# Attention block with a 16-head bias by distance: a rearranged prologue in front of the head loop

## What was changed

The distances come from an iota on GpSimd instead of a DMA, and the parameters are loaded through ScalarE's queue, ahead of the identity and w_in; x is loaded in four DMAs one after the other. 1/sqrt(8) is multiplied into w_in's q columns on VectorE. The high and copied bias vectors are formed on ScalarE instead of VectorE. The first head's q no longer comes by DMA: TensorE multiplies `split` by a 0/1 matrix `pick`, which also gives zeros in the remaining rows, and ScalarE and VectorE copy the result to `qb[0]`. The first head's k is sent in two halves of the tokens, the first behind the first two batches, and the second part of the high half by ScalarE's queue. The scores' product takes 33 of 64 rows, so that rows 33 to 63 are no longer filled with zeros; the remaining fills of the first buffers move from GpSimd to VectorE. The third and fourth v follow the norms, batch 2 of q and k is stored in block one, and the flag is read into registers in block one.

```diff
+        def value_fills(p):
+
+            return [(vst[p][:, :, :], 0.0), (vst[p][:, :, HD:HD + 1], 1.0)]
+        later_fills = minus_rows(1) + value_fills(1) + [(rd[:, :], 1.0)]
+        LATER = len(later_fills)
+
+        def load_keys(eng, part, rows, half):
+
+            t = slice(half * 2 * S, (half + 1) * 2 * S)
+            for c in range(2):
+                for r in rows:
+                    eng.dma_start(kb[0][ROW * c + r:ROW * c + r + HD, t], split[0:HD, part, t]).then_inc(first_in, 16)
 
...
-                load_x(0)
-                with nc.allow_non_contiguous_dma(reason="336 parameters"):
-                    for dst, name in ((off, "offsets"), (shp, "sharpness"), (amp, "amplitudes")):
-                        eng.dma_start(dst[:, :], io[name].rearrange("h k -> (h k)")
-                                      .rearrange("(g p) -> p g", p=PP)).then_inc(par_in, 16)
-                load_x(1)
-                eng.dma_start(rel, bass.AP(tensor=io["c_rel"].tensor, offset=0,
-                                           ap=[[0, PP], [1, GN]])).then_inc(rel_in, 16)
+                for b in range(B):
+                    load_x(b)
...
-                load_x(2)
-                load_x(3)
                 eng.dma_start(ident2[:, :], io["c_ident2"]).then_inc(consts_in, 16)
...
                 store_qk(eng, 0, qk_out)
-                eng.wait_ge(gh_ready, 1)
+                eng.wait_ge(kh_ready, 2)
+                load_keys(eng, 2, (0, 8), 0)
+                eng.wait_ge(gh_ready, 2)
                 eng.wait_ge(gl_ready, 1)
                 for src, dst in ((gv, g_dram), (gvh, gh_dram), (gvl, gl_dram)):
                     eng.dma_start(dst.rearrange("h (c n) -> c h n", n=HALF), src[:, :]).then_inc(g_out, 16)
+                eng.wait_ge(kl_ready, 2)
+                load_keys(eng, 3, (16, 24), 0)
                 store_qk(eng, 1, qk_out)
-
-                eng.wait_ge(filled, FILLS0)
-                eng.wait_ge(m_out, 16)
-                load_maxima(eng, 0, 0, head_in[0])
                 eng.wait_ge(g_out, 16 * 3)
                 load_bias(eng, 0, 0, head_in[0])
                 load_bias_parts(eng, 0, 0, head_in[0])
-
-                for ready, part, dst, rows in ((qh_ready, 0, qb[0], (0, 16)), (ql_ready, 1, qb[0], (8, 24)),
-                                               (kh_ready, 2, kb[0], (0, 8)), (kl_ready, 3, kb[0], (16, 24))):
-                    eng.wait_ge(ready, B)
-                    for c in range(2):
-                        src = split[0:HD, part, :]
-                        if part < 2:
-                            src = src.rearrange("p (b c n) -> p c b n", c=2, n=HALF)[:, c]
-                        for r in rows:
-                            eng.dma_start(dst[ROW * c + r:ROW * c + r + HD, :], src).then_inc(first_in, 16)
+                store_qk(eng, 2, qk_out)
+                eng.wait_ge(kl_ready, B)
+                load_keys(eng, 3, (16, 24), 1)
+                eng.wait_ge(bg_ready, 1)
+                eng.dma_start(bg_dram.rearrange("(o a) c -> o a c", o=1), bg_parts[:, :, :]).then_inc(bg_out, 16)
+                eng.wait_ge(consts_in, 64)
+                eng.wait_ge(m_out, 16)
+                eng.wait_ge(flag_ready, 1)
+                flag_value["SP"] = eng.value_load(flag[0:1, 0:1], min_val=0, max_val=1)
...
+                eng.memset(zeros[:, :].bitcast(F32), 0.0).then_inc(filled, 1)
+                eng.iota(rel, pattern=[[1, GN]], base=1 - S, channel_multiplier=0,
+                         allow_small_or_imprecise_dtypes=True).then_inc(rel_in, 1)
+                eng.memset(minus_half[:, :], -0.5).then_inc(filled, 1)
+                eng.memset(ones_row[:, :], 1.0).then_inc(filled, 1)
+                eng.memset(bg_ones[:, :], 1.0).then_inc(filled, 1)
+                eng.memset(pick[:, :, :], 0.0).then_inc(pick_ready, 1)
+                eng.wait_ge(pick_ready, 1)
+                eng.wait_ge(ident_in, 16)
+                for i in range(2):
+                    for r in (0, 16):
+                        eng.tensor_copy(pick[:, i, r + HD * i:r + HD * i + HD], ident[:, 0:HD]).then_inc(pick_ready, 1)
...
-                fill(6)
-                inverse_std(0)
-                eng.wait_ge(rstd_ready, 2)
-                fill(1)
-                inverse_std(1)
-                eng.wait_ge(rstd_ready, 4)
-                fill(2)
-                inverse_std(2)
-                square(0, 0, qh_ready)
-                eng.wait_ge(rstd_ready, 6)
-                eng.wait_ge(sq_ready, 1)
-                fill(3)
-                square(0, 1, kh_ready)
-                inverse_std(3)
-                square(1, 0, qh_ready)
...
                 eng.sem_inc(g_stored, 16)
+                for b in range(B):
+                    inverse_std(b)
+                eng.wait_ge(xn_ready, B)
+                square(0, 0, qh_ready)
+                square(0, 1, kh_ready)
+                square(1, 0, qh_ready)
                 square(2, 0, qh_ready)
                 square(3, 0, qh_ready)
-                eng.wait_ge(v_copied, B)
-                copy_v(eng, 0, 0)
...
             def _(eng):
+                with nc.allow_non_contiguous_dma(reason="336 parameters"):
+                    for dst, name in ((off, "offsets"), (shp, "sharpness"), (amp, "amplitudes")):
+                        eng.dma_start(dst[:, :], io[name].rearrange("h k -> (h k)")
+                                      .rearrange("(g p) -> p g", p=PP)).then_inc(par_in, 16)
                 eng.dma_start(ident[:, :], io["c_ident"]).then_inc(ident_in, 16)
                 eng.dma_start(win[:, :], io["w_in"]).then_inc(win_in, 16)
+                eng.dma_start(bgate[:, :], io["b_gate"].rearrange("(a n) -> a n", a=1)).then_inc(bgate_in, 16)
+                eng.wait_ge(filled, 1)
+                eng.activation(small[:, 16:17], zeros[:, 0:1], ACT.Exp)
...
                 def turn(b):
                     eng.wait_ge(xnT_ready, b + 1)
-                    eng.activation(xT[:, cols(b)], banks(0, 2), ACT.Copy).then_inc(xT_ready, 1)
+                    eng.activation(xT[:, cols(b)], banks(6 * (b % 2), 2), ACT.Copy).then_inc(xT_ready, 1)
 
                 def q_high(b):
                     eng.wait_ge(q_ready, b + 1)
-                    eng.activation(split[:, 0, back(b)], banks(2, 2), ACT.Copy, scale=QSCALE).then_inc(qh_ready, 1)
+                    eng.activation(split[:, 0, back(b)], banks(2, 2), ACT.Copy).then_inc(qh_ready, 1)
...
+                def bias_copies(_):
+                    eng.wait_ge(gsum_ready, 1)
+                    eng.activation(gvh[:, :], ps[:, 0, :], ACT.Copy).then_inc(gh_ready, 1)
+                    eng.activation(gv[:, :], ps[:, 0, :], ACT.Copy).then_inc(gh_ready, 1)
+
+                def first_queries(b):
+                    eng.wait_ge(fq_ps, b + 1)
+                    eng.activation(qb[0][:, b * HALF:(b + 1) * HALF], ps[:, 4, :], ACT.Copy).then_inc(fq_ready, 1)
+
+                def high_keys(_):
+                    eng.wait_ge(kh_ready, B)
+                    load_keys(eng, 2, (0, 8), 1)
+
+                for step, n in ((square, 0), (square, 1), (square, 2), (gaussian, 0), (turn, 0), (gaussian, 1),
+                                (q_high, 0), (turn, 1), (k_high, 0), (q_high, 1), (turn, 2), (gaussian, 2),
+                                (v_copy, 0), (k_high, 1), (q_high, 2), (k_square, 1), (turn, 3), (bias_copies, 0),
+                                (k_high, 2), (q_high, 3), (k_square, 2), (k_high, 3), (k_square, 3), (v_copy, 1),
+                                (high_keys, 0), (v_copy, 2), (first_queries, 0), (first_queries, 1), (v_copy, 3)):
                     step(n)
-                v_copy(B - 1)
...
-                stats_of(0)
-                moments(0)
-
+                def first_queries(b):
+                    eng.wait_ge(fq_ps, b + 1)
+                    eng.tensor_copy(qb[0][:, b * HALF:(b + 1) * HALF], ps[:, 4, :]).then_inc(fq_ready, 1)
+
+                for dst, value in minus_rows(0):
+                    eng.memset(dst, value).then_inc(kb_filled, 1)
...
+                for n, (dst, value) in enumerate(value_fills(0)):
+                    if n:
+                        eng.wait_ge(kb_filled, 3)
+                    eng.memset(dst, value).then_inc(kb_filled, 1)
+                stats_of(0)
+                moments(0)
                 stats_of(1)
+                moments(1)
                 normalise(0)
-                moments(1)
+                eng.wait_ge(win_in, 16)
+                eng.tensor_scalar(win[:, 2 * D:3 * D], win[:, 2 * D:3 * D], QSCALE, None, ALU.mult)\
+                   .then_inc(wq_ready, 1)
+                normalise(1)
                 stats_of(2)
-                normalise(1)
                 moments(2)
-
                 eng.wait_ge(sel_in, 32)
                 eng.tensor_copy(hselb[:, :], hsel[:, :]).then_inc(hsel_ready, 1)
...
                 last.then_inc(sel_ready, 1)
                 q_low(0)
-                stats_of(3)
```

(184 more changed lines are left out.)

9 lines of the change are left out of this document (removed).

## What the kernel has to compute

```python
def reference(x, w_in, w_gate, b_gate, amplitudes, sharpness, offsets, weight, bias):   # x: 4 x 1024 x 128
    x = x + attn(layernorm(x), w_in, w_gate, b_gate, amplitudes, sharpness, offsets)
    x = x + ffn(layernorm(x), weight, bias)                  # fp8-quantised 128 x 128 product
    return x

def attn(x, ...):
    H, HD = 16, 8
    k, v, q = split(x @ w_in, 3)                              # each 4 x 1024 x 128, cut into 16 heads of 8
    scores = einsum('bhqd,bhkd->bhqk', q, k) / sqrt(HD)
    # bias[h, key - query] = sum over 21 gaussians: amplitude * exp(-|sharpness| * (distance - offset)^2)
    weights = softmax(scores + bias)
    out = einsum('bhqk,bhkd->bhqd', weights, v)               # heads put side by side
    a, g = split(out @ w_gate + b_gate, 2)
    return a * sigmoid(g)
```

## Where the time went without the edit

| what | value |
|---|---|
| time, median of 3 runs (lowest to highest) | 629.25 us (627.89 to 629.95) |
| the profiled execution's own time | 628.96 us |
| its span in the trace | 627.1 us |
| mean granted TensorE clock, share of full speed | 0.955 |
| busy share of the span: PE / DVE / ACT / POOL | 91% / 89% / 88% / 16% |
| first instruction of the head loop on TensorE | 70.80 us |

### One profiled run, no edit

The page is one execution under the profiler, slowest core; times in us unless marked ns, Lnnn a source line. Parts: engine busy times, 40 slices in busy tenths (PEclk is TensorE's granted clock), DMA queues, the critical chain, the costliest instruction groups (busy, mean ns, idle before and its releaser), DMA issues.

```text
span 627.1 us, 12678 instructions
## 1 busy us (share of the span) xinstructions
PE 571.8 (91%) x3987; PEld 155.6 (25%) x3987; DVE 558.1 (89%) x686; ACT 551.1 (88%) x610; POOL 101.7 (16%) x96
## 2 busy tenths in 40 slices
PE   5794399999999999999999899999999999999945
PEld 2442022222222222222222122222222222225532
DVE  6975499999999999999999899999999999974885
ACT  2853399999999999999999999999999999983474
POOL 5731510010101010101010101010101100012630
PEclk8797599999999999999999999999999999999957
DMA  9127642516161616161617161616252434410004
GB/s 234 52 49 194 156 106 45 146 22 137 28 139 26 144 25 142 24 141 29 135 30 133 27 140 37 128 42 126 48 121 65 100 69 96 128 26 9 1 0 135
DMA packets 29819, 53.82 MB, mean 86 GB/s; under 512 B 9461, under 2 KB 20986, under 8 KB 28666
## 3 DMA queue, kind: packets, MB, share of 16 engines
q1 hardware_dynamic: 28954, 53.02, 37.4%
q10 hardware_dynamic: 848, 0.59, 0.3%
HBM read 43.27 MB, written 9.16 MB: 84 GB/s over the span
## 4 chain that ended last, share of the span: by engine, by line
ACT 38%; issue 31%; DVE 7%; DMA 7%; SPq 7%; PE 7%; POOL 1%; ACTq 1%; DVEq 0%; POOLq 0%
ACT pbuf L988 16%; ACT split L988 15%; ACT pbuf L996 3%; DVE pbuf L459 3%; PE ps L1188 3%; ACT split L996 2%; DMA qb<-m_scratch 2%; SPq L340 2%; DMA r_scratch<-dc 2%; PE ps L1232 1%; SPq L238 1%; DMA kb<-split 1%; ACT o_sbs L737 1%; SPq L244 1%; DMA x_sb<-in_L_attn_x 1%
## 5 line engine op out<-in xcount | busy, mean ns | idle before, releaser
L945 DVE TENSOR_TENSOR pbuf<-ps,t 128x1024 f32<-128x1024 f32 x192 | 229.9, 1216 | 21.6 <-PE ps L886 17.5
L945 DVE TENSOR_TENSOR split<-ps,t 128x1024 f32<-128x1024 f32 x192 | 231.3, 1222 | 12.0 <-PE ps L886 6.3
L988 ACT ACTIVATE pbuf<-pbuf 128x1024 f32<-128x1024 f32 x192 | 203.2, 1211 | 21.1 <-DVE pbuf L945 20.9
L886 PE MATMUL ps<-qb,kb 64*128 64x512 f16 x1024 | 183.6, 389 | 23.8 <-SPq L801 15.0
L988 ACT ACTIVATE split<-split 128x1024 f32<-128x1024 f32 x192 | 199.3, 1220 | 0.1
L911 PE MATMUL ps<-split,vst 128*32 128x512 f32 x1024 | 136.0, 604 | 1.0 <-ACT split L996 1.0
L911 PE MATMUL ps<-pbuf,vst 128*32 128x512 f32 x1024 | 136.4, 605 | 0.0
L886 PEld LDWEIGHTS ps<-qb,kb 64*128 64x128 f16 x1024 | 48.5, 92 | 309.6 <-DVE pbuf L945 115.1
L895 PE MATMUL ps<-t64s,ident 128*64 128x512 f16 x512 | 80.1, 393 | 0.0
L996 ACT ACTIVATE split<-ps 128x1024 f32<-128x1024 f32 x64 | 75.7, 1183 | 0.0
L996 ACT ACTIVATE pbuf<-ps 128x1024 f32<-128x1024 f32 x64 | 75.0, 1173 | 0.0
(11 more groups left out here) (144 smaller groups left out, 326.2 us busy)
## 6 DMA issues: line engine op xcount, KB each, us to landing
t<-g_scratch SPq DMA_DIRECT2D x16, 960.0 KB
kb<-k_scratch SPq DMA_DIRECT2D x120, 64.0 KB
t64s<-gh_scratch SPq DMA_DIRECT2D x16, 248.0 KB
t64s<-gl_scratch SPq DMA_DIRECT2D x16, 248.0 KB
qb<-q_scratch SPq DMA_DIRECT2D x60, 64.0 KB
x_sb<-in_L_attn_x SPq DMA_DIRECT2D x4, 512.0 KB, 6.7
q_scratch<-split SPq DMA_DIRECT2D x8, 256.0 KB, 3.3
k_scratch<-split SPq DMA_DIRECT2D x8, 256.0 KB, 3.6
```

The source lines that it names most:

```text
L886: last = eng.matmul(ps[:, u + c, :], kb[p][rows, keys], qb[p][rows, b * HALF:(b + 1) * HALF], start=True, stop=True)
L945: eng.tensor_tensor(slot(g, b), banks(unit(k), 2), t128[p][:, t * P:t * P + S], ALU.add).then_inc(z_ready, 1)
L988: eng.activation(buf, buf, ACT.Exp).then_inc(p_ready, 1)
```

## Forecast, written ahead of the run

The prediction took SyncE's queue ahead of the head loop to set the start, and ScalarE to fill the loop. It summed 9.5 + 2 - 1 = 10.5 us earlier, giving 618.7 us, between 613.5 and 623.5 us.

## Measured

Run time stayed within half a per cent, down by 0.41%.

The changed kernel takes 626.84 us (median of 8 runs, 625.32 to 628.08) against 629.71 us (median of 8 runs of before beside them): a ratio of 0.9959, 95% interval 0.9940 to 0.9977. It is faster by 2.9 us, where 10.5 us were forecast. The profiled execution took 625.92 us, its span is 624.1 us against 627.1 us.

What follows compares the result with a forecast made beforehand.

Steps and rivals of the forecast that it cites:

- about 1 us given back: Ahead of the head loop: batch 2's stores queued before k's second half, plus the picked q's copies, cost about 1 us.
- the forecast start: First score at the head loop's start: 10.5 us before the 70.80 us of the kernel before, 60.3 us.
- the k DMAs as issued right behind the split: SyncE queue before the loop: four k issues (4.1 us) and 4.5 us landing after 52.7 us; first score 9.5 us earlier.
- The earlier split: VectorE's last split of k before the loop: earlier without GpSimd's fills, less two one-partition fills and a delay; 2 us net.
- The feared slower case: Head loop, TensorE: 33-row products no longer paired, 0.1 us on each of 512 pairs, about 670 us; slower 0.04.
- Earlier starts passed to the end: Head loop: ScalarE is busy 60.00 of 60 us, so an earlier start should move the end by as much.

## Afterwards

### Why the prediction was wrong

The direction was right and the sum was wrong: 10.5 us forecast, 2.9 us measured. The prediction let SyncE issue the last four k DMAs right behind the last split (VectorE's step that makes the low part of k's last batch). For all else that holds the start back, the stores of batch 2 in that queue and the picked q (the first head's q, formed by TensorE), it put "about 1 us given back". That term is the failed step: between the last split and the issue of these DMAs passed 12.25 us.

- **Main cause.** SyncE issues in order, and the change leaves the four stores of batch 1 and puts the four stores of batch 2 ahead of the transfers that the first score waits for. VectorE had the last split ready at 47.84 us, 12.25 us before the queue came to the DMAs that send it (60.09 us). With the bias loads and these k DMAs put ahead of both stores, and nothing else changed, the first score came at 62.08 us instead of 68.55 us, and the kernel took 619.52 us (ratio to before 0.9845, 0.9811 to 0.9879) instead of 626.84 us (0.9959). So the order of the queue took some 7 us of the gain. That 619.52 us is within a microsecond of the 618.7 us forecast is in part luck: its start came 8.7 us earlier than before, not 10.5 us.
- **How the sum split.** Before, from the last split to the first score: 52.69 us, then 5.4 us until the remaining q DMAs were issued, 8.24 us of k issues, 4.47 us until the first score, 70.80 us. After: 47.84 us, then 12.25 us of queue, 3.10 us of k issues, 5.36 us until the first score, 68.55 us. Earlier split -4.85, queue +6.85, fewer issues -5.14, landing +0.89: -2.25 us. Against the forecast start (70.80 - 10.5 = 60.3 us), the queue is 11.25 us more than the 1 us granted, the split 2.85 us better, the issues 1.0 us better, the landing 0.9 us worse: 8.3 us too late.
- **The prediction took the k DMAs as issued right behind the split** (52.7 + 4.1 + 4.5 us). The four issues and their landing came near that (3.10 and 5.36 us). The queue's work ahead of them was known from the diff, but the issues were not added up against the time at which the split would be ready: an earlier split only makes the wait for the queue longer.
- **It counted one wait; there were three.** The first score also waits for the bias rows, issued from the same queue, and for the end of the prologue's block on every engine. With only the last four k DMAs moved forward, the first score came 1.15 us earlier (67.40 us): the bias loads, issued 2.8 to 3.3 us later, now landed last. With only the store of batch 2 put back, it came 3.3 us earlier, still behind the k DMAs. With both waits moved ahead of both stores it came 6.5 us earlier, and then the block's end set it: VectorE's last copy of the picked q ended at 60.58 us, VectorE was the last engine to end the block (60.8 us), and the first score came at 62.08 us.
- **Issue or bytes: for the k DMAs it was the issue.** From its issue to its landing the last k DMA took 5.63 us before, 5.90 us in the changed kernel with a store of 1 MB directly ahead, and 5.87 us with that store put back. The last bias load landed 8.44 us after its issue with the store of batch 2 issued right behind it, and 8.15 us with that store issued 4.9 us behind it. The Trainium skill, "DMA: Bandwidth & Descriptors", section "Queues, rings and completion order", says that each DMA engine consumes a queue's descriptors in order; that a store behind took so little is in line with it, and no run here tests it by itself. Why the bias rows take some 8 us to land, for the bytes ahead of them or otherwise, stays open: no run changed those bytes alone. What made the stores' issues themselves long (0.93 to 1.99 us each for batch 1 in the changed kernel, 0.58 to 1.26 us for batch 2) was not separated either.
- **The earlier split was mis-sized the other way**: 2 us forecast, 4.85 us measured. The normalisation of 3.40 us that was taken as free of GpSimd's fills (its settings of buffers to constants) ran beside one, at 9.70 us; without those fills each takes 2.14 us. The two one-partition fills that moved to VectorE ended at 5.2 us, while its next step waited for the parameters until 7.93 us.
- **The rivals.** The feared slower case, that products of 33 rows no longer run side by side (about 670 us), did not come: they cost what 64 rows cost (390 ns against 389 ns). The picked q did not set the changed kernel's start: its last copy ended at 62.9 us, and the k DMAs landed at 68.46 us. It set the start once the queue was put in order, at 62.08 us. With ScalarE's four k DMAs given to SyncE in addition, that copy ended 2.1 us earlier (58.47 us), but SyncE's longer queue then ended the block last (61.7 us) and the first score came at 62.93 us.
- **Earlier starts passed to the end only in part.** The head loop took 487.3 us against 487.6 us before, so the start's 2.25 us did pass, and with the queue put in order it took 487.4 us. But with only the k DMAs moved forward the start came 1.15 us earlier and the span was 0.2 us shorter (loop 488.2 us); with the store of batch 2 put back in addition, 2.2 us earlier and no shorter (488.9 us). With only that store put back, 3.3 us earlier at 626.6 us: 1.3 us went into a longer loop (488.6 us), and 3.3 us into the tail, where the profiled execution ran TensorE at a granted clock of 0.50 for 5 us of the gate, against 1.00. In time only the two kernels with both waits moved (0.9845, and 0.9868 with ScalarE's DMAs on SyncE) are clear of the changed kernel (0.9959, 0.9940 to 0.9977).
- **The longer loops go with the granted clock.** TensorE entered the loop at a granted clock of 0.50 (1.2 GHz), or fell to it within 0.4 us, and was back at 1.00 (2.4 GHz) 10.6 us after the first score in the changed kernel, 10.5 us with the queue in order and 10.9 us with ScalarE's DMAs on SyncE in addition (loops of 487.3, 487.4 and 487.7 us), but 12.0, 12.9 and 14.4 us after it in the three kernels whose loops took 488.2, 488.6 and 488.9 us. The kernel before (5.4 us, loop 487.6 us) is out of this order. No run changed the clock alone, so it is not shown to be the cause.

### What to carry to other kernels

Work moved off the critical engine gains little while the transfer of its result stands behind other issues in one in-order queue: here 2.9 us of a forecast 10.5 us. List that queue's issues in order, with the time at which each could go, and put everything that the next stage's first instruction waits for, all of it, ahead of stores that nobody waits for yet. Where several transfers gate a start, moving one only uncovers the next; here one move gave 1.15 us, another 3.3 us, and both waits ahead of both stores 6.5 us, until the end of the block on the slowest engine set the start. An earlier start is then still to be followed to the end: two of the five reordered kernels started 2.2 and 3.3 us earlier and took no less time clear of noise.

### What the runs showed of the hardware that was not expected

- Issuing from two queues at once saved nothing for one set of eight k DMAs. Split between ScalarE (four, 47.47 to 52.66 us) and SyncE (four, 48.30 to 53.93 us), in the kernel with the k DMAs moved forward, they took 6.46 us in all; the same eight from SyncE alone took 5.40 us. The Trainium skill, "DMA: Bandwidth & Descriptors", section "Issuing engines are not separate DMA queues", grants simultaneous issue only the saving of issue time; here not even that was seen. The two stretches also differ in what else was under way.
- VectorE's normalisations took longer beside GpSimd's work: eight took 2.13 us with GpSimd idle (25.27 us, changed kernel), and before 3.40 us beside one fill of 1.80 us, 3.70 us beside one squaring of 1.89 us, and 6.40 us beside three fills and two squarings. The Trainium skill, "GPSIMD Engine Reference", in its table of specifications, says that GpSimd's SBUF interfaces are shared with VectorE, with contention where a VectorE instruction runs in a two-port mode or has two SBUF inputs; the longer times agree with the sharing, and which mode ran no row shows.
- Halving the eight-row k DMAs did not shorten their landing: the last of 64 KB landed 5.63 us after its issue began (before), the last of 32 KB 5.90 us (after, behind a store of 1 MB) and 5.87 us (with that store put back). With the eight k DMAs of 64 KB under way (58 to 70 us, before) the DMA engines' share was 0.35 to 0.55 at 41 to 65 GB/s.
